# The two attentions of a fused decoder: softmax weights divided by their sums inside TensorE's transposes

## The diff under test

The row sums' reciprocals no longer scale `e`. One VectorE operation a pair writes four diagonal matrices (two heads, two halves) `dg` = identity times reciprocal, and each transpose of a piece of `e` becomes an ordinary float32 matmul with the piece as the stationary operand, as in the transpose, and the diagonal as the moving one. The copies from PSUM and the products with the values are as before.

```diff
@@ buffers @@
-                                  pt=w("a_pt", [P, 4, 384]), oT=w("a_oT", [P, KD, S]), gt=w("a_gt", [P, 4, 2])))
+                                  pt=w("a_pt", [P, 4, 384]), oT=w("a_oT", [P, KD, S]), gt=w("a_gt", [P, 4, 2]), dg=w("a_dg", [P, 4, 2, P])))
...
@@ VectorE, attention @@
                     link(dve.reciprocal(w["rr"][:, n2, :], w["sm"][:, n2, :]))
-                    for n in heads(p):
-                        for h in range(2):
-                            lo, hi = widths[h]
-                            ins = dve.tensor_scalar(w["e"][:, n % 4, lo:hi], w["e"][:, n % 4, lo:hi], w["rr"][:, n, h:h + 1],
-                                                    None, ALU.mult)
-                        ins.then_inc(s_norm, 1)
+                    slots = slice(2 * p % 4, 2 * p % 4 + 2)
+                    dve.tensor_tensor(w["dg"][:, slots].rearrange("p n h q -> p (n h) q"),
+                                      ident[:, :].rearrange("p (o q) -> p o q", o=1).broadcast_to([P, 4, P]),
+                                      w["rr"][:, n2, :].rearrange("p n (h o) -> p (n h) o", o=1).broadcast_to([P, 4, P]),
+                                      ALU.mult).then_inc(s_norm, 2)
@@ TensorE, self-attention @@
-                        ins = pe.transpose(banks[4 + n % 2][:, c], w["e"][:, n % 4, c], ident[:, :])
+                        ins = pe.matmul(banks[4 + n % 2][:, c], w["e"][:, n % 4, c], w["dg"][:, n % 4, int(a > 0), :],
+                                        start=True, stop=True)
@@ TensorE, cross-attention @@
-                            ins = pe.transpose(banks[4 + n % 2][:, kt * S + h * P:kt * S + (h + 1) * P],
-                                               w["e"][:, n % 4, h * S + kt * P:h * S + (kt + 1) * P], ident[:, :])
+                            ins = pe.matmul(banks[4 + n % 2][:, kt * S + h * P:kt * S + (h + 1) * P],
+                                            w["e"][:, n % 4, h * S + kt * P:h * S + (kt + 1) * P], w["dg"][:, n % 4, h, :],
+                                            start=True, stop=True)
```

More of the change, by code:

```diff
@@ L297, in build_program @@
                                   nm=w("x_nm", [P, NH, 2]), sm=w("x_sm", [P, NH, 2]), rr=w("x_rr", [P, NH, 2]),
-                                  e=w("x_e", [P, 4, 2 * S]), pt=w("x_pt", [P, 4, 2 * S]), oT=w("x_oT", [P, NP, S])))
+                                  e=w("x_e", [P, 4, 2 * S]), pt=w("x_pt", [P, 4, 2 * S]), oT=w("x_oT", [P, NP, S]), dg=w("x_dg", [P, 4, 2, P])))
         wg_q, wu_q, wd_q = (f_b[n] for n in ("wg_q", "wu_q", "wd_q"))
```

## The computation

```python
# self-attention: 8 batches (reshaped: b, s, h = x.shape), 16 heads of 16, causal
scores = jnp.einsum('bhqd,bhkd->bhqk', q, k) * scale
scores = jnp.where(causal[None, None], scores, -jnp.inf)
probs = jax.nn.softmax(scores / TEMP, axis=-1)
probs = probs * gate                       # per query token
out = jnp.einsum('bhqk,bhkd->bhqd', probs, v)
return (out.transpose(0, 2, 1, 3).reshape(b, s, h) @ w_out.T + b_out) * 0.1
...
# cross-attention: 16 heads of 64, keys and values from the context
scores = jnp.einsum('bqhd,bkhd->bhqk', q * SCALE, k)
attn = jax.nn.softmax(scores, axis=-1)
out = jnp.einsum('bhqk,bkhd->bqhd', attn, v).reshape(B, SQ, INNER)
return (out @ w_out + b_out) * jnp.tanh(gate[0])
```

## Baseline

| | |
|---|---|
| median of 3 runs | 1966.39 us (1962.31 to 1967.43) |
| profiled execution | 1963.19 us, its span 1961.4 us |
| busy over the span: PE, PEld, DVE, ACT | 1690.5, 1089.6, 1464.9, 953.2 us |
| granted TensorE clock, mean | 0.896 |
| transposes of self-attention | 384, from 1075.7 to 1362 us |
| transposes of cross-attention | 512, from 1396.6 to 1714 us |

### One profiled run, no edit

How to read it: one execution, slowest core, us unless ns; L and a number is a source line. 1 busy time by engine, 2 the same in 40 slices (tenths; PEclk the granted TensorE clock), 3 DMA queues, 4 the chain that set the end, 5 groups by cost and what they waited for, 6 DMA issues and landing times. The chain is left out here.

```text
span 1961.4 us, 37402 instructions
## 1 busy us (share of the span) xinstructions
PE 1690.5 (86%) x13074; PEld 1089.6 (56%) x13103; DVE 1464.9 (75%) x4137; ACT 953.2 (49%) x3228; POOL 362.7 (18%) x301
## 2 busy tenths in 40 slices
PE   6998899989999788796665999997899999856995
PEld 2334466636664444474333666664576766656884
DVE  5997799779986999566895787877577777722776
ACT  3563466435653455124784565564566566502221
POOL 0663055305550455000000000000000000011111
PEclk9998999989999899856786897888899999967998
DMA  6442143222331122102910000000011111014330
GB/s 225 114 138 92 46 113 103 69 56 85 107 88 30 50 62 48 45 34 78 224 71 1 1 2 2 1 2 1 22 44 54 55 44 44 1 41 116 101 118 9
DMA packets 78986, 124.28 MB, mean 63 GB/s; under 512 B 17422, under 2 KB 49551, under 8 KB 75216
## 3 DMA queue, kind: packets, MB, share of 16 engines
q1 hardware_dynamic: 76976, 117.68, 20.6%
q0 software_dynamic: 1824, 4.21, 0.6%
HBM read 89.31 MB, written 31.24 MB: 61 GB/s over the span
## 5 line engine op out<-in xcount | busy, mean ns | idle before, releaser
L1815 POOL TENSOR_TENSOR scan_out<-scan_out,bc 128x512 f32<-128x512 f32 x256 | 324.7, 1269 | 458.3 <-DVE gs L1281 369.3
L1326 DVE TENSOR_TENSOR_SCAN scan_out<-gbank,dbx 128x512 f32<-128x512 f32 x256 | 313.2, 1223 | 18.6 <-ACT dbx L776 1.3
L1953 PE MATMUL ybank<-scan_out,ident 128*128 128x512 f32 x512 | 292.8, 654 | 21.1 <-POOL scan_out L1815 20.6
L1914 PE MATMUL cbank<-gs,a_part 128*128 128x8 f16 x5120 | 169.3, 167 | 13.8 <-DVE gs L1313 12.0
L772 ACT ACTIVATE gbank<-ee,a_coef 128x504 f32<-128x504 f32 x256 | 173.5, 678 | 8.3 <-DVE scan_out L1326 2.4
L1285 DVE TENSOR_TENSOR dbx<-um,bc 128x504 f32<-128x504 f32 x256 | 170.9, 667 | 1.1 <-ACT dbx L776 1.0
L1834 POOL DMA_INDIRECT xs_dram<-x_row,pos_u x16 | 15.7, 980 | 837.6 <-DVEq L1752 833.0
L1914 PEld LDWEIGHTS cbank<-gs,a_part 128*128 128x128 bf16 x5120 | 149.8, 98 | 19.0 <-DVE gs L1313 12.7
L806 ACT ACTIVATE s_cur<-cbank 128x16 f32<-128x16 f32 x256 | 46.8, 183 | 207.9 <-PE cbank L1914 207.9
L1953 PEld LDWEIGHTS ybank<-scan_out,ident 128*128 128x128 f32 x512 | 78.3, 192 | 102.4 <-POOL scan_out L1815 89.1
L1907 PEld LDWEIGHTS cbank<-pparts,identb 128*128 128x128 bf16 x768 | 53.4, 103 | 145.6 <-ACT v_stage L790 76.5
(11 more groups left out here) (288 smaller groups left out, 3521.4 us busy)
## 6 DMA issues: line engine op xcount, KB each, us to landing
bc<-bcd SPq DMA_DIRECT2D x64, 512.0 KB, 4.9
w<-in_w SPq DMA_DIRECT2D x11, 1024.0 KB, 4.9
xs_dram<-no_row SPq DMA_DIRECT2D x1, 8995.0 KB, 56.2
kT_dram<-x_row SPq DMA_DIRECT2D x32, 256.0 KB, 5.1
v_dram<-v_stage SPq DMA_DIRECT2D x32, 256.0 KB, 4.8
x_kT<-kT_dram SPq DMA_DIRECT2D x8, 1024.0 KB, 4.8
x_v<-v_dram SPq DMA_DIRECT2D x8, 1024.0 KB, 4.9
v_ctx<-in_ctxT SPq DMA_DIRECT2D x32, 128.0 KB, 4.9
```

Source lines behind the costliest of these rows:

```text
L1326: dve.tensor_tensor_scan(hh[:, u % 2].rearrange("p b t -> p (b t)"), gbank[u % 2][:, :], dbx[:, u % 2].rearrange("p b t -> p (b t)"), 0.0, ...
L1815: pool.tensor_tensor(hc[:, u % 2, :], hh[:, u % 2].rearrange("p b t -> p (b t)"), bc[:, u // 4, 1, :], ALU.mult).then_inc(hc_ready, 1)
L1914: ins = pe.matmul(cbank[u % 2][:, m * B:(m + 1) * B], a_parts[a][:, k, m * P:(m + 1) * P], gs2[:, g, k * B:(k + 1) * B], start=False, stop ...
L1953: pe.matmul(ybank[u % 4][:, :], ident[:, :], hc[:, u % 2, :], start=False, stop=True, skip_group_check=True).then_inc(hc_used, 1)
```

## Measured

The kernel now needs 4.6% more time.

With the change the kernel takes 2051.1 us (median of 4 runs, 2048.28 to 2053.69), where before it took 1964.35 us in the runs beside it. The ratio is 1.0456, 95% interval 1.0419 to 1.0494: 87 us slower. The profiled execution took 2048.28 us, its span 2046.5 us. The direction and the doubled records were forecast; the size was not, 2100 us with a lower bound of 2060.

A forecast was written before the change was run, and what follows sets the result against it. The prediction took TensorE to bound both attentions: 1966 us before, plus 166 us for added records, minus 32 us of waits, gives 2100 us, between 2060 and 2135, with chance 0.97 for slower.

The forecast's parts named there:

- TensorE bounds both attentions: Both attentions: TensorE busy 47.51 and 48.69 of 50 us, VectorE 38.85 and 37.20, so work added to TensorE lands on the path.
- each product runs as two records: Products with diagonals in both attentions: two records each where a transpose is one, as 256 calls of line 1937 left 512.
- The price of a record: Changed products: 0.153 us a record from line 1937, adding 95 us in cross-attention and 71 in self-attention, together 166 us.
- the case in which the added records run at the transposes' pace: Both attentions: 896 added records at 0.12 us each would add 108 us instead of 166; no chance given.
- 32 us of waits come back: TensorE's waits for VectorE's scaling, 21.5 and 10.8 us: most of these 32 us counted back, with a little other idle time.
- the clock might shift: Granted clock, 0.90 in one attention and 1.00 in the other, may shift; it widens the range, with no size given.

## Looking back

### Why the forecast had the direction and missed the size

The forecast was 2100 us, between 2060 and 2135; measured were 2051.1 us, where the kernel before took 1964.35 us.

**The main cause.** TensorE bounds both attentions, and each 128x128 transpose of float32 weights, one record (one instruction in the profile), became a float32 product, two records; 896 more records of about 0.12 us stand on the path. Products with the plain identity in place of the transposes, and nothing else changed, took 2040.25 us against 1961.93 us, 78 of the change's 87 us. The kernel before with each transpose merely issued twice took 2031.41 us, 68 us over the kernel before. The whole change with each product issued twice added 200 us for 1792 records, 0.112 us a record.

**That TensorE bounds both attentions: right.** Its busy share stayed (48.69 and 48.59 of 50 us in cross-attention) while VectorE's and ScalarE's fell. With VectorE writing the diagonals in place of scaling, and TensorE's transposes left as they were (the division is then missing from the result), VectorE had 19 us less work in 250 us of self-attention, and the kernel got no faster (ratio 1.0038, 1.0012 to 1.0064).

**That each product runs as two records: right.** 512 became 1024 and 384 became 768. The Trainium skill, FP8 and Floating Point Precision, section TensorE Precision Notes, states that true FP32 takes four passes through the array. Four passes of 128 columns at 2.4 GHz would be an estimated 0.213 us a product; the trace has 2 x 0.1175 = 0.235 us, which agrees with it roughly.

**The price of a record: wrong, and the larger miss.** The forecast took 0.153 us a record from a group of four earlier products (0.61 us to the next group) and multiplied it by 16 and 12 records a pair. In the change 16 records take 1.88 us, 0.1175 us each. The four-record group and a twelve-record one of self-attention (1.54 us, from 1232.23 to 1233.77 us in the trace) differ by 0.93 us for eight records, 0.116 us each, so by this estimate about 0.15 us of the small group belonged to the group and not to its records. The term can be measured by taking every one of the 64 groups of each attention from its start to the start of the next group: in cross-attention they come to 66.7 us before and 125.4 us after, 59 us more, and in self-attention to 60.5 and 106.3 us, 46 us more. That is 105 us, not 166. The forecast had 108 us in it, as the case in which the added records run at the transposes' pace, and passed it over.

**That 32 us of waits come back: wrong.** TensorE's waits ahead of these records were 21.6 and 11.1 us before and are 26.0 and 12.7 us after. Four scalings took 1.01 us and one operation for the diagonals takes 0.69 us, but TensorE used to start after the first head's two scalings, 0.82 us behind the reciprocal's start, and now waits for both heads' diagonals, 1.04 us behind it. With one operation and one signal a head it starts after 0.69 us, the waits fall to 19.1 and 8.5 us, and the kernel takes 2036.36 us, 15 us less. Only 10.5 us of those are waits; the products' own groups are 6 us shorter too, and why is open. Most of each wait was never the scaling: the reciprocal itself comes late, right behind VectorE's work on the next batch's values, and TensorE is idle about 2 us at that place before and after. So the term has the wrong sign: 6 us more of waits in place of 32 us less.

**That the clock might shift: named, left out of the sum, and worth about 20 us.** The full clock is 2.4 GHz, a granted clock of 0.50 is 1.2 GHz. In self-attention TensorE has seven waits of about 2.2 us in each of the two kernels, one a batch. Before, the clock fell behind each of them, and after four of them it was back only some 10 us later or more. These windows of before run from such a wait (in the first) on; columns: us; busy (records) of PE, PEld, DVE, ACT, POOL; clock; DMA:

```profile
1215.00:1220.00 5.00, 2.75 (x22) 1.55 (x21) 4.59 (x16) 1.34 (x4) 0.00 (x0) 0.87 0.00 0
1220.00:1225.00 5.00, 5.00 (x32) 3.15 (x32) 4.31 (x19) 2.89 (x13) 0.00 (x0) 0.50 0.01 3
1225.00:1230.00 5.00, 5.00 (x24) 3.74 (x22) 2.33 (x9) 1.53 (x9) 0.00 (x0) 0.60 0.01 2
1230.00:1235.00 5.00, 5.00 (x49) 3.04 (x47) 4.46 (x15) 3.69 (x13) 0.00 (x0) 1.00 0.00 0
```

With the change there is one such wait, in the second of these windows, at which the clock holds:

```profile
1220.00:1225.00 5.00, 5.00 (x52) 3.55 (x50) 3.69 (x13) 4.15 (x19) 0.00 (x0) 1.00 0.01 3
1225.00:1230.00 5.00, 2.81 (x28) 2.02 (x24) 3.89 (x13) 1.44 (x6) 0.00 (x0) 1.00 0.00 0
```

Behind the other six it falls with the change too, but mostly comes back sooner, as here behind the wait that ends at 1187.86 us:

```profile
1186.00:1191.00 5.00, 3.14 (x16) 2.46 (x18) 3.26 (x10) 0.89 (x2) 0.00 (x0) 0.75 0.01 3
1191.00:1196.00 5.00, 4.95 (x46) 3.38 (x42) 4.00 (x16) 2.94 (x14) 0.00 (x0) 0.91 0.01 3
```

Reckoned from 5 us windows, an estimate, the clock stood at its lower level behind the seven waits for 61 us before and for 24 us with the change. Why it comes back sooner is open.

Over all of self-attention the clock rose. Both windows have the same columns; the first is of the kernel before, the second of the kernel after:

```profile
1070.00:1370.00 300.00, 271.26 (x1964) 182.41 (x1960) 234.13 (x882) 175.57 (x699) 0.00 (x0) 0.87 0.01 1
```

```profile
1070.00:1370.00 300.00, 277.82 (x2197) 211.43 (x2198) 200.60 (x639) 165.49 (x655) 0.00 (x0) 0.94 0.00 1
```

300 us at 0.87 lose 39 us of full clock, at 0.94 they lose 18 us: an estimate of 21 us given back. The groups that the change did not touch show the same. These are the scores and the output projection of self-attention, before and then after; the last columns are busy us, mean ns and idle us:

```profile
L2155 PE MATMUL ybank<-a_km,a_qT 32*128 32x128 f32 (+1 forms) x512 | 68.6, 392 | 2.3 <-ACT a_e L976 2.3
L1852 PE MATMUL gbank<-w_o,a_oT 128*128 128x256 f32 x64 | 21.2, 490 | 0.6 <-ACT a_oT L1035 0.6
```

```profile
L2154 PE MATMUL ybank<-a_km,a_qT 32*128 32x128 f32 (+1 forms) x512 | 61.0, 357 | 2.3 <-ACT a_e L976 2.3
L1851 PE MATMUL gbank<-w_o,a_oT 128*128 128x256 f32 x64 | 15.6, 386 | 0.6 <-ACT a_oT L1035 0.6
```

With the products with the values (62.4 to 57.3 us) and the causal mask (27.9 to 25.8 us) that is 20 us less for the same work. So self-attention adds up: 46 us more in the changed groups, 20 us less in the others, 4 us more of waits, 30 us, against the 28.8 us measured. It is no chance of one trace: the change made in self-attention alone cost 29 us at a clock of 0.96 between 1100 and 1350 us, with each product issued twice it was 0.96 too, and with a signal for each head 0.96. Nor did it need products: transposes issued twice held 0.96 and products with the identity 0.98, while the two kernels without added records had 0.88 and 0.86. What was tested is that more TensorE work a pair, of either kind, goes with the higher clock.

The clock also varies by itself: of 29 executions of the kernel before that ran beside the experiments, the four with a mean clock of 0.905 to 0.908 took 1947.86 to 1951.56 us, the others (0.891 to 0.899) 1958.29 to 1970.36 us. A difference of some 10 us between the medians of two kernels lies within that scatter.

The Trainium skill, TensorE: Matmul & The Clock Gate, section Part 4: PE-mode transpose, states that transposes do not count as busy for the clock in the way matmuls do; these runs, in which the transposes stand between matmuls, show no such difference, 0.96 against 0.96 to 0.98, and the measurement decides.

The sum mended by these terms is 1964 + 105 + 6 - 20 = 2055 us, against 2051.1 us measured. The forecast's 1966 + 166 - 32 = 2100 us was nearer than its terms: the products were priced 61 us too high and the clock's 20 us left out, and the waits, 38 us wrong the other way, hid nearly half of that. That was luck.

### What to carry to other kernels

A scaling folded into a transpose turns a one-record float32 transpose into a two-record product, so it pays only where TensorE has the room; here the engine that was relieved did not bound. Take the pace from a group as long as the one you forecast, start to next start, and check it against a long group, before multiplying a short group's mean. Where one operation replaces several, ask when the first consumer's part is ready, not when all of it is: a signal for each head was worth 15 us here.

### What the runs showed of the hardware

- The two records of a float32 product of 128x128 follow each other as fast as transposes do (0.1175 and 0.12 us), though their weight loads take longer (median 192 ns against 141 ns); two transposes in place of each of the 896 products took about 9 us less by the medians, so the longer loads were nearly hidden behind the matmuls, as far as medians from two chips can show it.
- More work on TensorE went with a higher granted clock in a stage broken by waits. With every transpose issued twice, the 512 second ones made cross-attention 52.9 us longer (0.103 us each, the clock at 0.99 over the stage before and then), and the 384 second ones made self-attention only 15.9 us longer (0.041 us each), with the clock from 1100 to 1350 us at 0.96 in place of 0.88.
